# Table lookups for two batch blocks per visit, with 1,026-element one-hot columns, in a DLRM tower

### Which function is being tuned?

```python
e = jnp.stack([tbl_0[ids[:, 0]], ..., tbl_25[ids[:, 25]]], axis=1)   # [2048, 26, 128]
all_emb = jnp.concatenate([r[:, None, :], e], axis=1)                # [2048, 27, 128]
gram = jnp.einsum('bfd,bgd->bfg', all_emb, all_emb)
z = gram[:, triu_i, triu_j]                                          # 351 pairs, k=1
h = jnp.concatenate([z, r], axis=1)                                  # 479
h = jnp.maximum(h @ W_top1 + b_top1, 0.0)                            # 512
h = jnp.maximum(h @ W_top2 + b_top2, 0.0)                            # 256
y = h @ W_top3
```

### What does the change do?

Blocks 0 and 1 have ten tables looked up (the eleventh is gathered for their eight tiles, so that 248 rows' gathers are issued instead of 240); blocks 2 and 3 have eleven. A visit of a table now makes its columns once for two blocks, 1,026 elements in six runs of 171 ids at a pitch of 172, and TensorE reads each column twice, once per block, into two accumulators. The ten visits for blocks 0 and 1 come ahead of all products, seven visits for blocks 2 and 3 among the products of block 0 and four among those of block 1. Columns have a ring of six places instead of one place per chunk, accumulators a ring of three instead of two, product banks three instead of four, and the gathered rows a ring of ten groups of four tables instead of three whole tiles. Block 1's looked-up rows are parked in DRAM too.

```diff
-LOOKUPS = (11, 11, 11, 11)
+LOOKUPS = (10, 10, 11, 11)
...
-ACT_COLUMNS = ((5,), (2, 5), (2, 5), (2, 5))
+ACT_COLUMNS = (2, 5)
...
+VISIT_BLOCKS = 2
+ID_RUN, ID_PITCH = 171, 172
+ID_ROWS = 3 * VISIT_BLOCKS
+WIDTH = ID_ROWS * ID_RUN
+WIDE_RING = 6
...
-ROWS_RING = 3
+ROWS_RING = 10
...
-LOW_RING = 3
+LOW_RING = 2
...
-STAGED_RING = 2
+STAGED_RING = 3
...
+ACC_RING = 3
...
-LENGTH = {"lookup": 38, "gram": 9, "layer1": 27, "layer2": 52, "output": 15, "turn": 5, "place": 0, "bottom": 0}
+LENGTH = {"lookup": 80, "gram": 9, "layer1": 27, "layer2": 52, "output": 15, "turn": 5, "place": 0, "bottom": 0}
 GATHER_LENGTH = 13
-GATHER_START = 60
-
-
-
-LOOKED_UP_IN = ((1, 2, 3), (), (), ())
+GATHER_START = 20
...
+VISITS = [(i, (b, b + 1)) for b in range(0, BLOCKS, VISIT_BLOCKS) for i in range(LOOKUPS[b])]
+FIRST_LATER = LOOKUPS[0]
+AMONG = (7, MOST - 7, 0, 0)
...
-                for b in range(1, BLOCKS - 1) for k, (q, j) in enumerate(((2, 1), (2, 3), (3, 1)))}
...
-LAYERS_AT = (None, 9, 9, 9)
+                for b in range(BLOCKS - 1) for k, (q, j) in enumerate(((3, 1), (3, 2), (3, 3)))}
...
+LAYERS_AT = (None, 10, 9, 9)
...
-    steps = [("lookup", 0, i) for i in range(LOOKUPS[0])]
+    steps = [("lookup", v, 0) for v in range(FIRST_LATER)]
...
-        others = [[("lookup", to, i)] for i in range(MOST) for to in LOOKED_UP_IN[b] if i < LOOKUPS[to]]
+        others = [[("lookup", FIRST_LATER + v, 0)] for v in range(sum(AMONG[:b]), sum(AMONG[:b + 1]))]
...
-PARKED_FROM = 2
...
+PARKED_FROM = 1
+PARKED = [(v, b) for v, (_, blocks) in enumerate(VISITS) for b in blocks if b >= PARKED_FROM]
...
+        def columns_of(v, c):
+
+            first = (v * CHUNKS + c) % WIDE_RING * WIDTH
+            return slice(first, first + WIDTH)
+
+        def wait_for_place(eng, v, c):
+
+            w, d = divmod(v * CHUNKS + c - WIDE_RING, CHUNKS)
+            if w >= 0 and d < CHUNKS - 1:
+                eng.wait_ge(onehot_used, w * (CHUNKS - 1) + d + 1)
+            elif w >= 0:
+                eng.wait_ge(accumulated, visited(w))
...
+                if (kind, x, y) == ("gram", 0, TILE_CHUNKS - 1):
+                    load_looked(1)
+                if kind == "layer1" and y == 1 and x + 2 < BLOCKS:
+                    load_looked(x + 2)
...
+                    n = groups_before(t) + g
+                    at_least(pool, transposed, n - ROWS_RING + 1)
...
-            def lookup(b, i):
-                n, fill = NUMBER[b, i], FILL["lookup", b, i]
-                v = VISIT[n]
-                at_least(pe, acc_out, fill - 1)
+            def lookup(v):
+
+                blocks = VISITS[v][1]
                 pe.wait_ge(table_split, v + 1)
                 for c in range(CHUNKS):
-                    if c in act_columns(n):
-                        pe.wait_ge(act_chunk_ready, columns_made(act_columns, n, c + 1))
+                    if c in ACT_COLUMNS:
+                        pe.wait_ge(act_chunk_ready, columns_made(ACT_COLUMNS, v, c + 1))
                     else:
-                        pe.wait_ge(onehot_ready, columns_made(dve_columns, n, c + 1))
-                    to, of = acc[:, fill % 2, :], onehot[0:ROW_PARTS, c, 0:BLOCK]
-                    pe.matmul(to, table_hi[0:ROW_PARTS, v % HIGH_RING, c, :], of, start=(c == 0), stop=False)
-                    last = pe.matmul(to, table_lo[0:ROW_PARTS, v % LOW_RING, c, :], of,
-                                     start=False, stop=(c == CHUNKS - 1))
+                        pe.wait_ge(onehot_ready, columns_made(DVE_COLUMNS, v, c + 1))
+                    column = onehot[0:ROW_PARTS, columns_of(v, c)]
+                    for k, b in enumerate(blocks):
+                        fill = FILL["lookup", v, b]
+                        if c == 0:
+                            at_least(pe, acc_out, fill - ACC_RING + 1)
+                        to, of = acc[:, fill % ACC_RING, :], column[:, k * BLOCK:(k + 1) * BLOCK]
+                        pe.matmul(to, table_hi[0:ROW_PARTS, v % HIGH_RING, c, :], of, start=(c == 0), stop=False)
+                        last = pe.matmul(to, raw_table(v, low=True)[0:ROW_PARTS, c, :], of,
+                                         start=False, stop=(c == CHUNKS - 1))
+                        if c == CHUNKS - 1:
+                            last.then_inc(accumulated, 1)
...
+            def act_chunk(v, c):
+
+                act.wait_ge(wanted_landed[v % WANTED_RING], landings(WANTED_RING, v))
+                wait_for_place(act, v, c)
+                made = columns_made(ACT_COLUMNS, v, c)
+                near = h1_and[0:ROW_PARTS, columns_of(v, c)]
...
-                    n = NUMBER[x, y]
-                    for c in act_columns(n + 1) if n + 1 < len(LOOKUP_STEPS) else ():
-                        act_chunk(n + 1, c)
-                    looked_up(x, y)
-                    if n == VISITS[VISIT[n]][-1] and VISIT[n] + HIGH_RING < len(VISITS):
-                        table_high_part(VISIT[n] + HIGH_RING)
+                    more = x + 1 < len(VISITS)
+                    if more and x:
+                        table_high_part(x + 1)
+                    if more:
+                        act_chunk(x + 1, ACT_COLUMNS[0])
+                    for b in VISITS[x][1]:
+                        looked_up(x, b)
+                    if more:
+                        act_chunk(x + 1, ACT_COLUMNS[1])
...
+            def build(v, some):
+                dve.wait_ge(wanted_landed[v % WANTED_RING], landings(WANTED_RING, v))
+                for c in DVE_COLUMNS:
+                    if c in some:
+                        wait_for_place(dve, v, c)
+                        dve.tensor_scalar(onehot[0:ROW_PARTS, columns_of(v, c)], ids_of(v, slice(0, ROW_PARTS)),
+                                          row_number[0:ROW_PARTS, c:c + 1], None, ALU.is_equal).then_inc(onehot_ready, 1)
...
-            build(0)
...
+            build(0, (0, 1, 3, 4))
...
-                    n = NUMBER[x, y]
-                    if n == VISITS[VISIT[n]][0] and VISIT[n] + 1 < len(VISITS):
-                        table_low_part(VISIT[n] + 1)
-                    if n + 1 < len(LOOKUP_STEPS):
-                        build(n + 1)
-                    if (x, y) == (0, LOOKUPS[0] - 3):
+                    build(x, (6, 7))
+                    if x + 1 < len(VISITS):
+                        build(x + 1, (0, 1))
+                        table_low_part(x + 1)
+                        build(x + 1, (3, 4))
...
```

More of the change, by code:

```diff
@@ L64 @@
 TILE_CHUNKS = RUN // CHUNK_GROUPS
-GRAM_RING = 4
+GRAM_RING = 3
 FEATURE_RING = 4
@@ L174 @@
 ORDER = order()
-LOOKUP_STEPS = [step for step in ORDER if step[0] == "lookup"]
 def accumulations():
@@ L181, in accumulations @@
     for kind, b, i in ORDER:
-        if kind in ("lookup", "layer1", "output"):
+        if kind == "lookup":
+            for block in VISITS[b][1]:
+                number[kind, b, block] = len(number)
+        if kind in ("layer1", "output"):
             number[kind, b, i] = len(number)
@@ L190, with visited, columns_made, raw_place @@
 FILL = accumulations()
+def visited(v):
+    return FILL["lookup", v, VISITS[v][1][-1]] + 1
 PAIRS_AFTER = {("gram", (b + 1) * BLOCK_TILES - 1, TILE_CHUNKS - 1): b for b in range(BLOCKS - 1)}
 PAIRS_AFTER["gram", TILES - 2, 0] = len(PARTS) - 2
-NUMBER = {(b, i): n for n, (_, b, i) in enumerate(LOOKUP_STEPS)}
-VISITS = [[n for n, _ in group] for _, group in groupby(enumerate(LOOKUP_STEPS), key=lambda e: (e[1][1] > 0, e[1][2]))]
-VISIT = [v for v, visit in enumerate(VISITS) for _ in visit]
-PARKED_FROM = 2
[L204 to L218, removed]
+PARKED_FROM = 1
+PARKED = [(v, b) for v, (_, blocks) in enumerate(VISITS) for b in blocks if b >= PARKED_FROM]
+DVE_COLUMNS = [c for c in range(CHUNKS) if c not in ACT_COLUMNS]
+def columns_made(of, v, c=CHUNKS):
+    return v * len(of) + sum(d < c for d in of)
+def raw_place(v):
+    return v % (LOW_RING + 1) if v < FIRST_LATER else (v - FIRST_LATER) % LOW_RING
+def raw_before(v):
+    return max((w for w in range(v) if raw_place(w) == raw_place(v)), default=None)
 def dlrm_tower(nc, xT, ids, onehot_ids, row_numbers, gathered, onehot_tables, w1, b1, w2, b2, w3, square,
@@ L240, in dlrm_tower @@
         index = sb("index", [P, TILES, NG], I32)
-        rows = sb("rows", [P, ROWS_RING, NG, D])
+        rows = sb("rows", [P, ROWS_RING, GROUP, D])
         features = sb("features", [P, FEATURE_RING, P // 2, SLOTS, 2])
@@ L263, in dlrm_tower @@
         w3_sb = sb("w3_sb", [P, M2])
[L265 to L268, removed]
+        h1_and, onehot = sb_as("h1", "onehot", [P, WIDE_RING * WIDTH])
+        h1 = h1_and[:, M1 * BLOCK:2 * M1 * BLOCK].rearrange("p (m n) -> p m n", n=BLOCK)
+        h1_hi = onehot[:, 0:M1 * BLOCK].rearrange("p (m n) -> p m n", n=BLOCK)
+        h1_lo = onehot[:, M1 * BLOCK:2 * M1 * BLOCK].rearrange("p (m n) -> p m n", n=BLOCK)
         h2 = [pairs[:, :, :, 1 + m, :] for m in range(M2)]
-        y_sb = distance[0:1, 0:BLOCK]
         turned = psum("turned", [P, 2, GROUP, P])
```

(114 more changed lines are left out.)

58 lines of the change are left out of this document (23 added, 35 removed).

### What does the profiler show before the change?

One profiled execution on the slowest core, in us unless ns is written; L12 is line 12 of the kernel. 1 busy time (PEld: TensorE's weight loads), 2 busy tenths in 40 slices (PEclk: granted clock), 3 DMA queues, 4 the chain that ended last, 5 costly groups with the idle time before them and its releaser, 6 DMA issues.

```text
span 391.3 us, 8620 instructions
## 1 busy us (share of the span) xinstructions
PE 348.5 (89%) x3372; PEld 279.8 (72%) x3372; DVE 249.9 (64%) x426; ACT 250.4 (64%) x370; POOL 252.7 (65%) x250
## 2 busy tenths in 40 slices
PE   0999985999999989999999799999399995999586
PEld 0778764788888767778788686868278783776575
DVE  4898998689999999999999014322243123221342
ACT  4577888889999988889896763645134552233122
POOL 4888887777777787777776477777777776000200
PEclk9999999899999999999999899999889999899899
DMA  8689884598687675677653499315963166000500
GB/s 207 195 225 254 217 199 135 146 277 223 185 230 205 160 224 144 168 212 218 172 138 119 125 183 368 93 54 135 281 259 86 56 144 154 2 2 18 130 8 0
DMA packets 42088, 62.10 MB, mean 159 GB/s; under 512 B 15715, under 2 KB 28517, under 8 KB 41664
## 3 DMA queue, kind: packets, MB, share of 16 engines
q1 hardware_dynamic: 34076, 45.21, 41.7%
q0 software_dynamic: 7808, 15.83, 15.5%
q10 hardware_dynamic: 164, 0.52, 0.4%
HBM read 50.21 MB, written 11.31 MB: 157 GB/s over the span
## 4 chain that ended last, share of the span: by engine, by line
PE 66%; POOL 11%; DMA 7%; DVE 4%; SPq 4%; issue 4%; ACT 4%; DVEq 0%; ACTq 0%
PE acc L534 15%; PE acc L535 15%; PE gram L564 11%; POOL rows L510 11%; PE acc L569 7%; PE acc L570 6%; PE acc L571 6%; PE turned L546 5%; DMA square<-products 4%; SPq L392 3%; PE acc L608 2%; SPq L385 1%; DMA rows<-in_tbl,index 1%; DVE pairs_lo L810 1%; DVE onehot L776 1%
## 5 line engine op out<-in xcount | busy, mean ns | idle before, releaser
L510 POOL DMA_INDIRECT rows<-in_tbl,index x240 | 249.6, 1040 | 80.6 <-issue 71.6
L776 DVE TENSOR_SCALAR onehot<-wanted,row_number 125x513 fp32r<-125x513 int32 (+1 forms) x275 | 163.3, 665 | 6.1 <-PE acc L535 4.6
L534 PE MATMUL acc<-onehot,table_hi 125*128 125x512 f32 x352 | 144.8, 411 | 14.5 <-DVE onehot L776 11.5
L535 PE MATMUL acc<-onehot,table_lo 125*128 125x512 f32 x352 | 141.5, 402 | 0.0
L534 PEld LDWEIGHTS acc<-onehot,table_hi 125*128 125x128 f32 x352 | 67.8, 192 | 32.2 <-issue 12.8
L535 PEld LDWEIGHTS acc<-onehot,table_lo 125*128 125x128 f32 x352 | 68.2, 194 | 14.6
L564 PEld LDWEIGHTS gram<-features 128*54 128x54 f32 x2048 | 59.0, 134 | 16.6 <-issue 13.6
L564 PE MATMUL gram<-features 128*54 128x52 f32 x2048 | 65.1, 219 | 4.3 <-ACT features L642 2.2
L669 ACT ACTIVATE onehot<-distance,row_number 125x512 fp32r<-125x512 f32 x77 | 55.9, 726 | 17.1 <-PE acc L535 15.1
L664 ACT ACTIVATE distance<-wanted,row_number 125x513 f32<-125x513 int32 (+1 forms) x77 | 56.0, 727 | 2.6 <-DMA wanted<-in_onehot_ids 1.6
L630 DVE COPY products<-gram 117x416 f32<-117x416 f32 x32 | 18.8, 587 | 51.8 <-PE gram L564 35.0
(11 more groups left out here) (41 smaller groups left out, 272.9 us busy)
## 6 DMA issues: line engine op xcount, KB each, us to landing
table_raw<-in_tbl SPq DMA_DIRECT2D x21, 448.0 KB
wanted<-in_onehot_ids SPq DMA_DIRECT2D x33, 256.5 KB, 5.6
parked<-staged SPq DMA_DIRECT2D x22, 256.0 KB, 3.1
looked<-parked SPq DMA_DIRECT2D x2, 2816.0 KB, 13.7
square<-products SPq DMA_DIRECT2D x64, 84.5 KB
rows<-in_tbl,index POOLq DMA_INDIRECT x240
wanted<-in_onehot_ids SPq DMA_DIRECT2D x11, 256.0 KB, 4.7
table_raw<-in_tbl SPq DMA_DIRECT2D x21, 52.0 KB
```

The source lines that it names most:

```text
L510: pool.indirect_dma_start(out=rows[:, t % ROWS_RING, f, :], out_offset=None, in_=gathered[f], in_offset=bass.IndirectOffsetOnAxis(ap=index ...
L534: pe.matmul(to, table_hi[0:ROW_PARTS, v % HIGH_RING, c, :], of, start=(c == 0), stop=False)
L535: last = pe.matmul(to, table_lo[0:ROW_PARTS, v % LOW_RING, c, :], of, start=False, stop=(c == CHUNKS - 1))
L776: dve.tensor_scalar(onehot[0:ROW_PARTS, c, 0:columns(n)], ids_of(n, slice(0, ROW_PARTS)), row_number[0:ROW_PARTS, c:c + 1], None, ALU.is_e ...
```

### How long did it take before?

| | |
|---|---|
| median of 3 runs | 391.02 us (387.87 to 397.04) |
| profiled execution | 393.12 us |
| its span, granted clock | 391.3 us, 0.974 |
| TensorE busy | 348.5 us (89%) |
| VectorE, ScalarE busy | 249.9, 250.4 us (64% each) |
| GpSimd busy | 252.7 us (65%), 240 gathers |
| table cast (ScalarE, 125x1024), mean | 1.05 us, 22 times |
| eviction of a lookup (ScalarE, 128x512), mean | 0.58 us, 44 times |
| a turned group (ScalarE, 128x512), mean | 0.65 us |

### What happened to the run time?

Slower: a run takes 1.6% more time than it did.

The changed kernel takes 396.96 us (median of 10 runs, 394.39 to 399.03) against 391.06 us before in the same series: ratio 1.0164, 95% interval 1.0118 to 1.0209. The forecast was 383 us. The profiled execution took 402.05 us, more than any of the ten, at a granted clock of 0.945 where the ten had 0.948 to 0.961, so its waits are read for their places and not summed to the last microsecond.

The account below looks back on a forecast made before the run. TensorE was taken to bound the kernel almost everywhere, the makers of columns the first stage. 391 - 5.7 (TensorE work) + 2 (idle before the first product) - 4 (later gains) = 383 us, range 372 to 394.

Parts of the forecast that it names:

- 2 us of idle time ahead of the first product: End of first stage: first product near 105 us with 27 us idle on TensorE, against 25 before; a loss of 2 us.
- The work of TensorE: Lookups: 42 instead of 44 take 6.9 us off TensorE, eight more gathered features put back 1.2; 5.7 us less.
- The cost of a wide column: VectorE's columns: 0.665 us at 513 elements, estimated 1.2 us with 513 more; six and a subtraction take 8.4 us a visit.
- What binds the first stage: First stage: makers of columns bind it, ten visits at 9 to 9.5 us; ScalarE's work is some 8.1 us.
- The gathers: Gathered rows, only in the slower case: 248 gathers at 1.04 us and their gaps come late for the last tiles.
- slower case: Column ring and ScalarE's order stop TensorE about 1 us in each of 21 visits, gathers late: 402 us; over 2% slower: 0.11.
- What was to come back later: Behind the first product: VectorE less loaded, block 0's pairs land under lookups, a third of 10.6 us waits goes; together 4 us.

### Why was the prediction wrong?

The main cause first. The change was to take 5.7 us of work off TensorE, and instead TensorE stood idle longer: 52.6 us of the profiled span (400.2 less 347.6 busy) against 42.8 before. It stood for two things. One is a ScalarE that a late table load held for 8.8 us, which stopped TensorE for 10.5. The other is gathered rows that came later than its order asked for them, 7.9 us in all instead of 3.0. Half the clock followed these gaps: a mean granted clock of 0.945 in 400.2 us, at two levels, is about 44 us at the lower one, against 20 before (0.974); with 0.955, the mean of the ten other executions, it is about 36.

The forecast was a sum, 391 less 5.7 us of work, plus 2 us of idle time ahead of the first product, less 4 us behind it. The two profiled executions, 391.3 and 400.2 us, give the same three terms. TensorE's busy time fell by 0.9 us and not by 5.7, since more of it ran at half the clock. Its idle time ahead of the first product rose by 4.5 us and not by 2: it was 16.1 us before, where the forecast had read 25, and 20.6 after, since the hole of 10.5 us came in place of 3.0 us for rows and of 3.2 us for columns. Behind the first product the idle time rose by 5.3 us (26.7 to 32.0), where it was to fall by 4. That last term is the one that failed most: 7.9 us of waits for rows lie there, and the forecast had put them at nothing.

The two causes lie behind each other, and mending one exposes the other: with the table loaded early alone the kernel took 398.7 us, and waits for rows took the place of the hole (15.0 us in all); with the turns ordered later alone it took 394.1, with both 393.5. The rest was the speed of the gathers, which with both edits still ended at 346 us and held the last tiles for 9.1 us. They are slow beside the wide columns, which VectorE makes at twice the rate per element; with the ids in three runs instead of six, besides the two edits, the columns took 1.27 us instead of 0.78, no wait for rows was left, and the kernel took 385.4 us, 0.9805 of before. The same layout alone also left no wait for rows, but it kept the hole and took 399.3 us. So the loss of 1.6% lies in the supply of TensorE, and the three edits together turn it into a gain. How much each of them gives beside the other two is not shown: the layout in three runs was tried alone and with both other edits, and not with one of them.

Point by point:

- **The work of TensorE.** Two lookups of 3.4 us less and eight turned features more, together 5.7 us less, was the forecast. No run measures it alone. With the three edits together TensorE was busy for 340.2 us, 8.3 less than before, part of which is clock (0.982 against 0.974), and the ratio to before, 0.9805, is that of the forecast (383 to 391). With eleven tables put back for all blocks, and eight gathers fewer, the kernel took 399.2 us, at a ratio to before of 1.0152 against 1.0164 for the change; there the waits for rows went as the work came back.
- **The cost of a wide column.** This step failed. The forecast took 0.665 us for 513 elements and added the time of 513 more, to get 1.2 us; the page after has 0.778. The columns of before showed two rates already: 0.482 us for 512 elements in one run and 0.736 us for 513 in three runs, 0.25 us more for one more element. At 1,026 elements six runs gave a median of 0.756 us and three runs 1.274. So 514 more elements cost 0.27 us from 512 on, and 513 more cost 0.54 us from 513 on: twice the rate. The error doesn't explain the time by itself: with the ids in three runs and nothing else changed a column took VectorE 1.21 us (152.8/126), as forecast, and the kernel 399.3 us. By the Trainium skill's page "VectorE: DVE Perf Modes", section "Mode 2×_2P — use both read ports for one tensor", an operation with one source in SBUF takes two elements a cycle if the outermost non-unit dimensions of source and destination are even, or odd and equal. The destination here is one run of 512, 513 or 1,026 elements. One run of 512 ids and six runs of 171 are even, three runs are odd and unequal to the destination's, and all four measured columns agree with it.
- **What binds the first stage.** The forecast called it bound by the makers of columns at 9 to 9.5 us a visit, with the first product near 105 us and 27 us of idle time on TensorE ahead of it. TensorE was busy for all of 20 to 80 us and had the ten visits behind it at about 91 us. The first product came at 107.4 us with 20.6 us of idle time, 10.5 of it the one hole. So the forecast was near by luck: the load of the next table waited for the last visit, and ScalarE's cast of it stood ahead of the copies that the turns needed. The step that failed is the reading of ScalarE as a sum of busy times (8.1 us for the work on one table); its list in order, and what each entry waits for, was not read at the seam between the two stages.
- **The gathers.** The forecast gave them a place only in its slower case, at 1.04 us and a gap each, and took the mean for a constant. The pace depends on what VectorE does at the same time: 1.25 us for a gather and its gap from 240 us on, 1.30 (100 us by 77) beside the columns of 0.736 us for 513 elements, 1.43 (100 us by 70) beside the wide ones. The page "GPSIMD Engine Reference" of the Trainium skill, section "Specifications", says that GpSimd shares its SBUF interfaces with VectorE and is in contention with it in two-port modes. The kernel with the ids in three runs agrees: 76 gathers instead of 70 in the same 100 us, at the same share of DMA.
- **What was to come back later.** The forecast counted 4 us, from pairs that land under the lookups of block 1 and a VectorE that is less loaded. Nothing came back: the full-width layers waited 11.9 us for pairs, against 10.6 before. For block 0 the split of the pairs on VectorE waits until the last looked-up rows have gone to DRAM, whose buffer shares its memory; VectorE stood 9.3 us there, and TensorE 3.2.
- **The slower case** of the forecast (402 us) was the right side with a mechanism that was wrong in its first half. It had the ring of six columns stop TensorE in every visit, and the trace shows no such stop: TensorE's waits for columns are 9.8 us, once, at the start. Its second half, gathers that come late, did show: in the changed kernel at 184 and 214 us, and with the table loaded early and the turns ordered later before the last tiles, 9.1 us.

### What carries over to other kernels?

When an order of work is fixed ahead, a stage that gets faster meets the next stream at its old pace: list every stream that feeds the bounding engine with its own end time, and see which of them a faster stage doesn't shift. Read in-order engines as lists at the seams between stages, since one entry that waits for a load holds everything behind it. And where single edits show nothing, look at whether the wait has only changed its name; here two of three single edits didn't lower the time, and the three together took the ratio to before from 1.0164 to 0.9805.

### What did the runs show of the hardware?

- The number of runs in a source changed VectorE's rate: 1,026 int32 ids compared into fp32r took 0.756 us (median) from six runs of 171 and 1.274 us from three of 342, with as many ids read and the same output.
- The faster column was paid for by GpSimd: with it the gathers' busy time was 1.072 us in the mean of the whole kernel, and 1.013 with the slower columns; the last of 248 ended at 346.2 us and 332.0 us.
- A gap on TensorE can cost more than its length: behind the 10.5 us hole the granted clock was 0.82 from 100 to 120 us, which is the lower of its two levels (1.2 and 2.4 GHz) for about a third of that stretch.
